# Issuing the stores of convolution outputs from ScalarE's queue instead of SyncE's

### What does this kernel compute?

```python
def _branch(x5, w, g, b, axis):
    y = jnp.moveaxis(x5, axis, 1)
    p = jnp.stack([y.max(axis=1), y.mean(axis=1)], axis=1)
    z = lax.conv_general_dilated(p, w, window_strides=(1, 1, 1), padding=[(1, 1), (1, 1), (1, 1)], dimension_numbers=('NCDHW', 'OIDHW', 'NCDHW'))
    mu = z.mean()
    var = ((z - mu) ** 2).mean()
    z = (z - mu) * lax.rsqrt(var + EPS) * g + b
    gate = jax.nn.sigmoid(z)
    return x5 * jnp.moveaxis(gate, 1, axis)
...
out = 0.25 * (y1 + y2 + y3 + y4)
...
x = x + _L0_conv_ref(_gn(x), ...)
```

### Which lines change?

The function that stores a unit's output moves out of SyncE's program and takes the queue as an argument. ScalarE calls it: for the first unit of a step at the start of its next step, for a late unit in the step in which it was copied, ahead of the square of the new tile. SyncE no longer stores unit outputs; at the end it waits for the units before it loads into their places.

```diff
+        def unit_store(e, q, kind, u, queue):
+
+            queue.wait_ge(unit_out, e * NU + q + 1)
+            src = unit_output(e, kind, u)
+            if kind == "2":
+                rows = z2_d[e, CO * CB2 * u:CO * CB2 * (u + 1), :].rearrange("(k c) (m n) -> (c m) k n", k=CB2, n=N2)
+                queue.dma_start(rows, src.rearrange("p (k n) -> p k n", n=N2)).then_inc(z2_out[u % RING2], 16)
...
@@ SyncE, step1 @@
-                for e, q, kind, u in placed(b, i - 1) if i else placed(b - 1, STEPS - 1):
-                    unit_store(e, q, kind, u)
@@ SyncE, end @@
-                for e_, q, kind, u in placed(B, SECOND - 1):
-                    unit_store(e_, q, kind, u)
...
-                    unit_store(e, first_high + number, kind, u)
                     if kind == "2" and u >= old["2"]:
                         k = (u - old["2"]) // 2
                         left[k] -= 1
                         if not left[k]:
+                            sp.wait_ge(unit_out, e * NU + first_high + number + 1)
                             sp.dma_start(V[:, k, :], xt[0, 0, k]).then_inc(y_in[k], 16)
@@ ScalarE, step1 @@
                 prior = lagged(i, 1, first, last)
+                if i or not first:
+                    for e, q, kind, u in place(b, i - 1, 0) if i else place(b - 1, STEPS - 1, 0):
+                        unit_store(e, q, kind, u, nc.scalar)
                 rows(0, 2)
                 for e, q, kind, u in late(b, i):
                     unit(e, q, kind, u)
...
                 if not last:
                     act.wait_ge(nm_up, n + 1)
+                if not (first and i == 0):
+                    for e, q, kind, u in late(b, i):
+                        unit_store(e, q, kind, u, nc.scalar)
+                if not last:
                     nc.scalar.activation(JUNK, V[:, slot, :], ACT.Square, bias=RM[:, g0, 0, t0:t0 + 1],
                                          accum_out=SQ[:, par:par + 1]).then_inc(squared, 1)
```

More of the change, by code:

```diff
@@ L489, in unit_in @@
                 queue.dma_start(IN1B[H:2 * H, u, :].rearrange("h (t w) -> h t w", w=W), rows).then_inc(in1[u], 16)
+        def unit_store(e, q, kind, u, queue):
[4 more added lines that the diff above has]
+                queue.dma_start(rows, src.rearrange("p (k n) -> p k n", n=N2)).then_inc(z2_out[u % RING2], 16)
+            elif kind == "34":
+                rows = z34_d[e, CO * CB34 * u:CO * CB34 * (u + 1), :].rearrange("(k c) (m n) -> (c m) k n", k=CB34,
+                                                                                n=2 * N34)
+                queue.dma_start(rows, src.rearrange("p (k n) -> p k n", n=2 * N34)).then_inc(z34_out[u % RING34], 16)
+            else:
+                queue.dma_start(z1_d[e, T // 2 * u:T // 2 * (u + 1)].rearrange("t h w -> h t w"),
+                                Z1B[0:H, u, :].rearrange("h (t w) -> h t w", w=W)).then_inc(z1_out[u], 16)
         def p1_store(e, queue, up):
@@ L553, in pads @@
                     sp.dma_start(s1_d[:, tt, :], zero[0:B, 0:HW]).then_inc(pads_out, 16)
[L555 to L567, removed]
             def units_in(b, i):
```

### What does the profiler show before the change?

One profiled execution on the slowest core, in us unless ns is written; L12 is line 12 of the kernel. 1 busy time (PEld: TensorE's weight loads), 2 busy tenths in 40 slices (PEclk: granted clock), 3 DMA queues, 4 the chain that ended last, 5 costly groups with the idle time before them and its releaser, 6 DMA issues.

```text
span 3421.3 us, 46702 instructions
## 1 busy us (share of the span) xinstructions
PE 2751.1 (80%) x12388; PEld 1758.5 (51%) x12388; DVE 3050.4 (89%) x2850; ACT 2438.8 (71%) x6285; POOL 1484.0 (43%) x1297
## 2 busy tenths in 40 slices
PE   6788998999999899999999899447666666665665
PEld 4566765676676676676676575233332222322232
DVE  6999999999999899899899899239999888887888
ACT  4677777677676686776786777127887788776777
POOL 2698666676676586676676676300000000000000
PEclk8889999999999999999999999778888888888788
DMA  3256676766675675776775774688999999999998
GB/s 129 96 198 206 196 237 200 210 219 215 200 235 185 208 235 167 233 241 178 230 223 186 219 239 147 153 250 351 424 411 412 405 391 392 394 392 387 373 383 361
DMA packets 231872, 899.24 MB, mean 263 GB/s; under 512 B 80281, under 2 KB 141885, under 8 KB 176117
## 3 DMA queue, kind: packets, MB, share of 16 engines
q1 hardware_dynamic: 229109, 890.97, 74.4%
q0 software_dynamic: 1712, 2.79, 0.5%
q10 hardware_dynamic: 768, 2.41, 0.2%
HBM read 575.64 MB, written 320.43 MB: 262 GB/s over the span
## 4 chain that ended last, share of the span: by engine, by line
POOL 30%; issue 23%; DMA 18%; ACT 8%; DVE 7%; PE 3%; SPq 3%; POOLq 1%; ACTq 0%; DVEq 0%
POOL S L746 10%; DMA S<-z_d 9%; DMA out<-S 6%; POOL S L759 6%; POOL S L755 5%; ACT S L946 3%; POOL S L752 3%; POOL S L774 3%; POOL S L769 2%; ACT S L971 2%; ACT S L921 2%; PE PS L1359 2%; DVE S L1199 2%; SPq L476 2%; DVE S L1123 1%
## 5 line engine op out<-in xcount | busy, mean ns | idle before, releaser
L1359 PE MATMUL PS<-S 112*128 112x448 bf16 (+1 forms) x2688 | 698.4, 419 | 386.9 <-DVE S L1199 380.3
L1253 PE MATMUL PS<-S 120*128 120x392 f32 (+3 forms) x2304 | 746.4, 476 | 77.1 <-DMA S<-p_d 77.0
L1278 PE MATMUL PS<-S 128*128 128x224 f32 x3584 | 750.6, 370 | 68.6 <-DMA S<-x 52.0
L1278 PEld LDWEIGHTS PS<-S 128*128 128x128 f32 x3584 | 707.4, 200 | 90.5 <-issue 52.7
L746 POOL TENSOR_TENSOR S<-S 128x2240 f32<-128x2240 f32 x96 | 476.2, 4960 | 499.8 <-DVE S L1086 498.0
L1359 PEld LDWEIGHTS PS<-S 112*128 112x128 bf16 (+1 forms) x2688 | 280.1, 112 | 752.5 <-DVE S L1199 438.3
L1253 PEld LDWEIGHTS PS<-S 120*128 120x128 f32 x2304 | 434.2, 194 | 304.8 <-issue 300.6
L851 ACT ACTIVATE S<-S 128x56 bf16<-128x56 f32 x2048 | 487.2, 246 | 5.8 <-issue 5.8
L1204 DVE SCALAR_TENSOR_TENSOR S<-S 128x3136 f32<-128x3136 f32 x128 | 446.0, 3485 | 44.3 <-ACT S L946 40.1
L1199 DVE TENSOR_TENSOR S<-PS,S 128x1344 f32<-128x1344 f32 (+1 forms) x384 | 455.2, 1239 | 15.4 <-PE PS L1359 15.4
L1095 DVE TENSOR_REDUCE S<-S 128x28 f32<-128x1568 f32 x256 | 442.4, 1768 | 0.0
(11 more groups left out here) (116 smaller groups left out, 2874.1 us busy)
## 6 DMA issues: line engine op xcount, KB each, us to landing
S<-x SPq DMA_DIRECT2D x256, 1568.0 KB, 11.3
out<-S SPq DMA_DIRECT2D x128, 1568.0 KB, 17.1
S<-p_d SPq DMA_DIRECT2D x768, 122.5 KB
p_d<-S SPq DMA_DIRECT2D x16, 3360.0 KB, 10.6
z_d<-S SPq DMA_DIRECT2D x128, 196.0 KB, 9.4
S<-z_d SPq DMA_DIRECT2D x16, 1568.0 KB, 22.3
S<-p_d SPq DMA_DIRECT2D x174, 140.0 KB
p_d<-S SPq DMA_DIRECT2D x16, 1344.0 KB, 14.1
```

The source lines that it names most:

```text
L1253: last = nc.tensor.matmul(dst, band_[:, tap, :], src, start=(number == 0), stop=(number == TAPS - 1), skip_group_check=True)
L1278: ins = nc.tensor.matmul(PS[:, HSUM, 0:HB], IDN, V[:, i % SLOTS, ch * HB:(ch + 1) * HB], start=(ch == 0), stop=(ch == HW // HB - 1))
L1359: ins = nc.tensor.matmul(dst, GT[0:k, j % 2, s, :], SELR[0:k, j % ROWS, cols], start=(s == 0), stop=(s == 2))
```

### How fast was the old version?

| | |
|---|---|
| median of 3 runs | 3434.16 us (3425.02 to 3444.11) |
| profiled execution, its own time | 3423.12 us |
| its span in the profile | 3421.3 us |
| busy: TensorE / VectorE / ScalarE / GpSimd | 2751.1 / 3050.4 / 2438.8 / 1484.0 us |
| first pass, 300 to 2000 us: VectorE / ScalarE busy | 1615.28 / 1243.58 us |
| after the first pass, 2200 to 3421 us: VectorE / ScalarE busy, share of DMA engines | 1003.69 / 899.96 us, 0.95 |

### What happened to the run time?

Change in run time: -0.25%.

The changed kernel takes 3418.85 us (median of 20 runs, 3412.1 to 3433.25) against 3429.44 us for the kernel before (20 runs): a ratio of 0.9975, with a 95% interval from 0.9963 to 0.9987. That is 8.6 us by the ratio, between 4.5 and 12.7 us, and about a quarter of the 31 us that were forecast.

The account below looks back on a forecast made before the run. The prediction took VectorE to set the first pass's pace (1615.28 us busy of 1700 us). Ring wait 28 plus turn 11 minus issuing 8 gave 31 us off 3434: 3403 us, range 3378 to 3434.

Parts of the forecast that it names:

- The turn: Between the passes: the last two stores go out about 10 us earlier from ScalarE's queue; 11 us with the freed queue.
- the freed queue: At the turn between the passes: SyncE's queue without the stores, counted within the 11 us; the reflection puts it at about 1 us.
- The ring wait: First pass, ScalarE waiting for stores before rewriting a ring place: about 3.5 us from each of some 8 places, 28 us.
- The cost of issuing on ScalarE: Over the pass: 144 stores at 0.42 us, 60 us, mostly in ScalarE's idle time; 8 us put on VectorE's path.
- The way to a slower kernel: Stores stall ScalarE: one in four takes about 4 us, 36 stalls, loss 72 us, time 3475 us; chance of slower 0.12.

### Why the forecast of 31 us less became 8.6 us

**The cause of the outcome.** The gain is made by the stores at the turn between the two passes; those of the steady first pass add none that can be measured. With only the stores of the last stretch issued by ScalarE the kernel was 11.7 us faster (ratio 0.9966, 0.995 to 0.9982), which covers the 8.6 us of the whole change; with only the stores of the steady first pass issued by ScalarE it did not move (ratio 1.0008, 0.9995 to 1.0021). The two parts add up to the whole within their intervals.

**The turn, forecast as 11 us from earlier last stores: about right in size, but by two ways.** SyncE's queue works in order, and the last two stores stood in it behind twelve others and four loads of whole tiles. The trace of the kernel before has the last output copied at 2261.04 us, the issue of the last two stores from 2268.56 to 2276.47 us, and the sigmoid that needs them reloaded at 2285.50 us. With the stores on ScalarE's queue the way from the last copy to the sigmoid fell from 24.5 to 16.3 us. Another 4.4 us, for which the forecast had about 1 us (the freed queue), were gained ahead of it, from the last stores of pooled planes to the last copy (100.8 to 96.4 us). That this part needs the stores out of SyncE's queue shows in four traces with them there (100.8 to 101.6 us) and two without (96.4 and 96.5 us). It is there already when SyncE has issued the input loads of the last units: 64.1 to 66.1 us after those stores in the four, 59.5 and 59.8 us in the two. By what exactly SyncE is held up there was not tried. The Trainium skill, "Perfetto Trace Analysis", section "DMA Optimizations", says that it may make sense, above all in loops, to give inputs to one issuing engine and outputs to another. At the turn the runs agree, by 11.7 us; in the loop of the steady first pass, with the units' outputs moved in the same way, nothing was gained (ratio 1.0008).

**The ring wait, forecast as 28 us: wrong.** This is the step that failed. ScalarE copies each unit's output into a small ring and first waits until the store of the output that was there has landed. The argument was: these waits are 66 us; a waiting unit's matmuls end about 3.5 us before the store has landed; so each of eight places gives back 3.5 us. It asked only when ScalarE could do this copy, and not what it needs after it. Behind the unit's matmuls TensorE runs the sums of the next tile, 5.46 us, and ScalarE must have them, and then the mean, before it can go on to the normalisation for which VectorE waits. From the start of the unit's matmuls to the copy of the mean the trace shows 13.48 us with the wait for the store and 13.48 us without it. A run in which SyncE merely issued two stores of each entry earlier took ScalarE's waits for stores down from 66.0 to 1.4 us, while its waits for TensorE grew from 369.4 to 433.6 us: together 435.4 us before and 435.0 us there. VectorE's seven long waits for the normalisation stayed (50.5 us before, 53.7 us there). That run gained 5.5 us (1.4 to 9.6 us) where 25 us were to be seen if the waits had counted, and its trace shows none of the 5.5 us in the steady pass. So the term was worth 5.5 us at most by that median, not 28, and nothing by the traces: one wait took the place of another that ended as late.

**The cost of issuing on ScalarE, forecast as 8 us: not measured by itself.** The forecast counted 144 stores; the trace has 176 (128 + 32 + 16). With the steady stores alone on ScalarE the time rose by 2.7 us, between 1.7 us less and 7.2 us more. That is the cost less whatever the vanished waits were worth: an estimate from these two runs is 2.7 us if they were worth nothing, and 8.2 us if they were worth the 5.5 us above. In the traces the six entries from the first to the last of VectorE's long waits took 1589.6 and 1588.1 us in the two kernels with the steady stores on ScalarE, and 1580.8 to 1586.7 us in the three with these stores as before. The trace of the changed kernel shows how the cost is paid: from 300 to 2000 us ScalarE idles 55.6 us behind its issues (95 times) and 13.8 us behind those just ahead of the square (39 times), and the normalisation starts 4.77 us after the copy of the mean instead of 4.31 us, 0.46 us in each entry at the place where VectorE waits for it. That VectorE has work while ScalarE issues elsewhere is argued, not shown.

**The way to a slower kernel, priced at 3475 us: did not come.** It had one store in four stall ScalarE by 4 us. In the steady pass of the changed kernel the longest issue of a store on ScalarE's queue took 0.60 us, and most took 0.38 us. Stalls were seen only at the turn, two of them, 6.87 and 5.14 us.

**Left open.** In the traces the second pass, from the sigmoid to the end, took 1143.9 and 1147.7 us in the two kernels whose last stores ScalarE issues, and 1133.3 to 1136.7 us in the three that differ from the kernel before at most in the steady pass. From the last stores of pooled planes to the end the two have 1260.4 and 1256.4 us, and those three 1259.6 to 1262.8 us: most of the about 12.6 us by which the turn became shorter is not seen at the end of these single executions. The timings, with 11.7 us (6.2 to 17.2) for the stores at the turn alone and 8.6 us (4.5 to 12.7) for the whole change, show that a gain reaches the end. How much of it is regularly given back in the second pass, and by what, stays open.

### What carries over to other kernels?

Before a wait is priced, follow the waiting engine one step further: what does it need next, and is that later than what it waits for? A wait that another engine's work covers is worth next to nothing, however many microseconds the list of waits gives it. Where one queue carries both loads and stores in order, look at the places where a single late store gates the next phase: taking it out of the line paid 11.7 us here, while the roughly 160 stores of the steady pass, taken out in the same way, paid nothing.

### What did the runs show of the hardware?

The issue of a store is not of fixed length. On ScalarE's queue most stores of the changed kernel took 0.38 us to issue, but one at the turn took 6.87 us from 2245.91 us, so that ScalarE's next copy came after 7.03 us of idling, and the last one took 5.14 us. What holds such an issue up is not shown. The 6.87 us lie within the 11.29 us from 2242.64 us that SyncE spent on issuing one input load; but with only the stores of the last stretch on ScalarE, two stores issued within SyncE's 10.11 us on the same load took 0.38 and 1.73 us, and the last stores of both kernels, 5.14 and 3.65 us, were issued while SyncE issued nothing. In the kernel before, one of the last two stores took 7.38 us on SyncE's queue.

What the last stores lacked in SyncE's queue was a place in line: from the last copy at 2261.04 us to their issue at 2268.56 us SyncE was busy issuing the stores and tile loads ahead of them, one store for 6.84 us. The Trainium skill, "DMA: Bandwidth & Descriptors", section "Issuing engines are not separate DMA queues", says that DMAs of all issuing engines run on the same 16 DMA engines and interleave, and that issuing from several saves only the time to start them, which is usually small. The runs agree that time to issue is what was saved at the turn, but here it was not small: the issue of the last store ended 15.4 us after the last copy in the kernel before and 5.5 us after it in the changed one.

A reload that is of use 4.3 to 4.5 us after its issue when the last tile load was issued more than 10 us earlier took 17.8 us when it was issued right behind four tile loads of 1568 KB each on the same queue. Whether its place in the queue or the transfers of the tiles delayed it was not tried.
